# Attention stage of a four-layer graph network: the leaky input of the output projection added up on GpSimd, projected one unit later, and a stage opening without a barrier

## The chip, the cores and the metric

One core of a Trainium2 chip. The metric is the device time of one execution in microseconds (us), lower is better; the median of the timed runs counts. Engines are named as in the profile: PE (TensorE, matmul), DVE (VectorE), ACT (ScalarE), POOL (GpSimd), SP (SyncE, which issues the transfers). A matmul in fp32 appears as two instructions.

## What is computed

Four graph layers follow each other, each with a residual and a layer norm: hypergraph attention, multi-head graph attention, a causal step network, and a Chebyshev layer. The change is in the second one. x is 8 x 1024 x 64, the graph 1024 x 1024, and there are 8 heads of width 128:

```python
def gat_layer(x, graph, W, b):
    h = x @ W
    s = jnp.einsum('bnd,bmd->bnm', h, h) * graph
    s = jnp.where(s == 0.0, NEG_INF, s)
    a = jax.nn.softmax(s, axis=2)
    return jnp.einsum('bnm,bmd->bnd', a, h) + b
heads = jax.vmap(lambda W, b: gat_layer(flow_x, graph, W, b))(Wh, bh)
cat = jnp.moveaxis(heads, 0, 2).reshape(B, N, H * D)
x = jax.nn.leaky_relu(cat, negative_slope=0.01)
out = gat_layer(x, graph, W_out, b_out)
return jax.nn.leaky_relu(out, negative_slope=0.01)
```

and then x = layernorm(x + that).

## The kernel before

`multi_head_gat` walks over units: one (batch, head) or one (batch, "out") each, 64 head units and 8 out units. An out unit is the second attention, over the projected heads of a batch; it is placed among the heads of the next batch, behind its head 2 (`if h == 2`), and the last two stand at the end. The list `units` with its index u orders every engine; each engine has a loop over u and, within it, over i = 0 to 7, the eight row tiles of 128 x 1024 scores of the unit. In iteration u:

- PE makes the scores of tile i + 2 (`score`, L1198, of unit u, or of u + 1 for i = 6 and 7) into one of two PSUM buffers of two banks, which it may do once the tile before last is masked. Beside them it mixes unit u - 1 (`mix`, L1229, in five portions at i = 3 to 7, into all four banks of `ps_m`), projects the mixed values of unit u - 2 by the head's weights (`project`, L1237, i = 0, banks 0 and 1), makes the query of unit u + 1 (`product`, L1218, i = 1, banks 2 and 3), and projects u - 2 to the output's 64 columns (`project_out`, L1245, i = 2, bank 0).
- DVE masks tile i (`mask`, L1501: adds the fence, -1e16 where the graph has no edge, and takes the row's least value at once) and transposes tile i - 3 (`turn`, L1513).
- ACT takes the exponential of tile i (L1328) and scales tiles 3, 5 and 6 by the inverse sum (L1335). At i = 0 it takes the mixed values of u - 2 out of PSUM (`take`, L1344, two halves) and writes z, the head with its bias, to `cat` (`add_bias`, L1353, two halves); at i = 1 it writes 0.99 relu(-z) to `below` (`fall`, L1359, two halves) and copies the query (L1389), at i = 2 it copies the projected part (L1396).
- POOL makes the inverse sums (L1455), scales the other five tiles (L1461), and at i = 3 adds the part to the hidden values of the batch (`h_fold`, L1476).

The leaky relu is z + 0.99 relu(-z); its projection is made as the sum of two, in PSUM:

```python
def project_out(u):
    pe.wait_ge(e["g_biased"], 2 * heads(u) + 2)
    for q, source in enumerate((cat, below)):
        flat = source[:, :, :, :].rearrange("p t g n -> p (t g n)")
        for k in range(2):
            mm = nc.tensor.matmul(ps_m[k * C:(k + 1) * C, 0, :], w_out[:, units[u][1], :], ...
```

In some iterations (`X_AT`: the one of each batch's head 6) PE transposes the next batch's x at i = 1, ahead of the product (`fold_x`, L1205, bank 1, after both halves of fall), and ACT copies it (L1382). In others (`HIDDEN_AT`) PE transposes a batch's finished hidden values (L1252), which go to DRAM and come back in another layout for the out unit's mixing. After an out unit come `out_rows` (L1259, L1261), a leaky step on DVE (L1517) and a layer norm on POOL with two sums on DVE (L1522).

The stage opens with a block of its own: SP loads all weights and the graph (one transfer of 4 MB), PE and ACT make W W^T of each head (L1069 to L1082, `A_table`), DVE makes the fence of eight tiles (L1062); a barrier over all engines ends it. Then the main block loads x and begins.

## Time and profile before

| | us |
|---|---|
| Median of 3 timed runs | 3126.76 |
| Lowest and highest | 3122.89 and 3130.12 |
| The profiled execution's own time | 3131.33 |
| Its span, first to last instruction | 3129.5 |
| Attention stage in it | about 884 to 2522 |

The busy time of an engine is that of its instructions; waits are not in it. In the timeline a line is one instruction, or several alike merged (x4); brackets hold the idle time of the engine before it and who ended it. Matmul ends are modelled, so pitches from start to start are safer than lengths.

### The profile page before, as it was taken

How to read it: one execution, taken by the hardware profiler on the slowest of the kernel's cores; microseconds unless marked ns; L12 is line 12 of the kernel's file. 1: busy time of each engine (PE TensorE's matmuls, PEld its weight loads, DVE VectorE, ACT ScalarE, POOL GpSimd, SP SyncE). 2: the span in 40 equal slices, each digit the busy share in tenths (PEclk: the TensorE clock that was granted, in tenths of full speed). 3: DMA queues.
4: the chain of work that ended last, by engine and by line, in shares of the span. 5: the costliest groups of instructions: out<-in, count | busy, mean ns of one | idle time of the engine just before them, and what ended most of it. 6: DMA issues, size and time to landing. Idle time of an engine off the chain costs nothing. (4 is left out here: it accounts for less than half of the span.)

```text
span 3129.5 us, 66729 instructions
## 1 busy us (share of the span) xinstructions
PE 2721.4 (87%) x27839; PEld 1208.7 (39%) x27839; DVE 2423.5 (77%) x2730; ACT 1996.2 (64%) x2747; POOL 1861.3 (59%) x1413
## 2 busy tenths in 40 slices
PE   5878878878639999999999999999999759599997
PEld 3212222211114444444444444444444347374443
DVE  5898988889639889898899989899899511331998
ACT  3788888878527787887878878788788511120110
POOL 1688887888616677777776777767767523300000
PEclk7999999999869999999999999999999979789999
DMA  4000000000040020020200202002010130410000
GB/s 132 7 1 7 1 14 1 8 7 8 14 104 2 2 36 2 2 39 2 39 2 2 39 2 39 2 2 39 2 22 2 22 91 1 100 24 0 4 10 14
DMA packets 178838, 66.37 MB, mean 21 GB/s; under 512 B 164962, under 2 KB 174434, under 8 KB 178530
## 3 DMA queue, kind: packets, MB, share of 16 engines
q1 hardware_dynamic: 176946, 61.83, 9.7%
q8 instruction: 223, 3.65, 0.5%
q14 instruction: 85, 0.70, 0.1%
q10 hardware_dynamic: 1584, 0.20, 0.0%
HBM read 47.33 MB, written 14.68 MB: 20 GB/s over the span
## 5 line engine op out<-in xcount | busy, mean ns | idle before, releaser
L1501 DVE CUSTOM_DVE_ANT_0 g_tile<-g_ps_s,g_fence 128x1024 f32<-128x1024 f32 x576 | 705.2, 1225 | 165.3 <-PE g_ps_s L1198 105.1
L1513 DVE STREAM_TRANSPOSE g_turned<-g_tile 128x1024 f32<-128x1024 f32 x576 | 714.5, 1241 | 13.7 <-POOL g_tile L1461 12.5
L1461 POOL TENSOR_TENSOR g_tile<-g_tile,g_row_inv 128x1024 f32<-128x1024 f32 x360 | 681.7, 1894 | 28.3
L1328 ACT ACTIVATE g_tile<-g_tile,g_least 128x1024 f32<-128x1024 f32 x576 | 656.8, 1142 | 38.5 <-DVE g_least L1501 38.3
L333 POOL TENSOR_TENSOR h_weighted<-h_elu,h_coef 128x1024 f32<-128x1024 f32 x256 | 605.5, 2370 | 116.6 <-DVE h_elu L942 104.1
L1455 POOL TENSOR_TENSOR g_row_inv<-g_row_sum,g_minus_one 128x1 f32<-128x1 f32 x576 | 317.1, 554 | 467.2 <-ACT g_tile L1328 466.9
L1198 PE MATMUL g_ps_s<-g_x_fold,g_query 64*128 64x512 f32 x2048 | 578.7, 644 | 18.2 <-DVE g_least L1501 17.0
L1229 PE MATMUL g_ps_m<-g_turned,g_x_value 32*64 32x256 f32 x16384 | 524.4, 383 | 0.0
L1229 PEld LDWEIGHTS g_ps_m<-g_turned,g_x_value 32*64 32x64 f32 x16384 | 335.2, 131 | 286.2 <-issue 225.8
L546 PE MATMUL h_ps_c<-h_hT,h_pick 64*64 64x512 f32 x2048 | 287.0, 631 | 155.0 <-DVE h_shifted L917 154.7
L917 DVE SCALAR_TENSOR_TENSOR h_shifted<-h_ps_c,h_agg,h_beta 128x1024 f32<-128x1024 f32 x256 | 327.4, 1279 | 53.4 <-PE h_ps_c L546 45.8
L740 ACT ACTIVATE h_ps_e<-h_shifted,h_agg 128x1024 f32<-128x1024 f32 x256 | 285.4, 1115 | 76.5 <-DVE h_elu L942 76.0
L737 ACT ACTIVATE h_reluv<-h_shifted,h_agg 128x1024 f32<-128x1024 f32 x256 | 293.4, 1146 | 60.2 <-DVE h_shifted L917 54.0
L942 DVE SCALAR_TENSOR_TENSOR h_elu<-h_ps_e,h_reluv 128x1024 f32<-128x1024 f32 x256 | 312.6, 1221 | 22.4 <-ACT h_ps_e L740 6.2
L1335 ACT ACTIVATE g_tile<-g_tile,g_row_inv 128x1024 f32<-128x1024 f32 x216 | 246.7, 1142 | 64.6 <-POOL g_row_inv L1455 64.6
L1198 PEld LDWEIGHTS g_ps_s<-g_x_fold,g_query 64*128 64x128 f32 x2048 | 162.8, 188 | 274.6 <-DVE g_least L1501 162.7
L1921 POOL TENSOR_TENSOR k_rstd<-k_var,k_minus_half 128x8 f32<-128x8 f32 x8 | 13.1, 1638 | 366.6 <-DVE k_var L2126 366.6
L2026 PE MATMUL k_ps_a<-k_pool_w,k_gT 128*128 128x512 f32 x512 | 230.2, 593 | 0.0
L1344 ACT ACTIVATE g_mixed<-g_ps_m 128x512 f32<-128x512 f32 x144 | 78.2, 595 | 190.1 <-PE g_ps_m L1229 190.1
L546 PEld LDWEIGHTS h_ps_c<-h_hT,h_pick 64*64 64x64 f32 x2048 | 54.0, 133 | 361.0 <-DVE h_shifted L917 335.5
L557 PE MATMUL h_ps_g<-h_weighted,h_collect 128*32 128x512 f32 x1024 | 145.6, 644 | 10.1 <-POOL h_weighted L333 10.1
L2063 ACT ACTIVATE k_gT<-k_ps_b 128x256 f32<-128x256 f32 x64 | 24.4, 381 | 175.4 <-PE k_ps_b L2016 175.4
(343 smaller groups left out, 3186.7 us busy)
## 6 DMA issues: line engine op xcount, KB each, us to landing
g_x_value<-x SPq DMA_DIRECT2D x32, 256.0 KB, 6.2
g_h_value<-g_hidden SPq DMA_DIRECT2D x32, 256.0 KB, 5.5
h_weighted<-in_adj SPq DMA_DIRECT2D x8, 512.0 KB, 10.8
adjT<-h_adjT SPq DMA_DIRECT2D x8, 512.0 KB, 6.0
g_graph<-in_adj SPq DMA_DIRECT2D x1, 4096.0 KB
c_adjT<-adjT SPq DMA_DIRECT2D x1, 4096.0 KB, 14.4
k_adjT<-adjT SPq DMA_DIRECT2D x1, 4096.0 KB
h_x_rows<-in_x SPq DMA_DIRECT2D x10, 256.0 KB, 3.8
```

The lines of the kernel that those rows point to most:

```text
L333: nc.gpsimd.tensor_tensor(weighted[turn % (2 * QUADS)][:, :], elu1[turn % 2][:, :], coef[p % 2][:, :], ALU.mult).then_inc(e["h_w_ready"], 1)
L546: mm = nc.tensor.matmul(ps_c[lane(k), half_cols(m)], pick[lane(m), feature(turn), :], hT[p % 2][k][lane(m), :], start=True, stop=True, til ...
L737: nc.scalar.activation(reluv[turn % 2][:, :], shifted[turn % 3][:, :], ACT.Relu, bias=at).then_inc(e["h_relu_ready"], 1)
L917: nc.vector.scalar_tensor_tensor(shifted[turn % 3][:, :], ps_c[:, :], agg[p % 2][:, feature(turn):feature(turn) + 1], beta[p % 2][:, :], A ...
L942: nc.vector.scalar_tensor_tensor(elu1[turn % 2][:, :], ps_e[:, :], 1.0, reluv[turn % 2][:, :], ALU.min, ALU.add).then_inc(e["h_elu_ready"], 1)
L1198: mm = nc.tensor.matmul(ps_s[n % 2][:, r * HN:(r + 1) * HN], query[index(u) % 2][half, i * P:(i + 1) * P], score_rhs(u)[half, :], start=Tr ...
L1229: mm = nc.tensor.matmul(ps_m[k * C:(k + 1) * C, g, 0:NT * ROWS], value(u)[rows, m, :], turned[index(u) % 2][rows, m, :, :].rearrange("p t ...
L1328: nc.scalar.activation(tile[k][:, :], tile[k][:, :], ACT.Exp, bias=least[k][:, :], scale=-1.0, accum_out=row_sum[k][:, :]).then_inc(e["g_p ...
L1455: nc.gpsimd.tensor_tensor(row_inv[k][:, :], row_sum[k][:, :], minus_one[:, :], ALU.pow).then_inc(e["g_inverted"], 1)
L1461: nc.gpsimd.tensor_tensor(tile[k][:, :], tile[k][:, :], row_inv[k][:, :].broadcast_to([P, N]), ALU.mult).then_inc(e["g_scaled_pool"], 1)
L1501: nc.vector.tensor_tensor_reduce(out=tile[k][:, :], in0=ps_s[n % 2][:, :], in1=fence[:, i, :], scale=1.0, scalar=-LOWEST, op0=ALU.add, op1 ...
L1513: nc.vector.transpose(turned[index(u) % 2][:, :, i, :], tile[n % SLOTS][:, :].rearrange("p (m n) -> p m n", n=ROWS)).then_inc(e["g_turned" ...
```

## The change

It has five parts, all in `multi_head_gat`.

1. POOL adds `cat` into `below` at i = 5 of the iteration in which they were written (`g_joined`). `project_out` then multiplies `below` alone, and does so one iteration later, at i = 0 behind `project`, into bank 2. The last head of all (`at_once`) keeps the two products and its old place.
2. `product` moves from i = 1 to i = 2, behind one more score, and waits until the part of u - 3 is copied out of bank 2. On ACT the copy of the part moves ahead of the exponential of tile 2, and the query copy behind it.
3. `add_bias` waits for the add of the unit before, `fall` for its project_out.
4. The out units move behind head 3 of the next batch, and `HIDDEN_AT` one iteration later.
5. The block of the opening and its barrier go. Its work stands at the head of each engine's program in the main block. Transfers: the head weights first, then x, then the graph in eight transfers with their own semaphores and the value layout of x between the second and the third, then biases and output weights. DVE makes the fence of tile i right before mask i of unit 0, and b_below before the last one.

```diff
-        setup = events(bank, "g_loaded g_zeroed g_ident_ready g_ident2_ready g_graph_zero "
...
-
-            @block.sync
-            def _(sp):
-                for k in range(2):
-                    half = slice(k * C, (k + 1) * C)
-                    sp.dma_start(w_head[half, :, :], io["L1_gnn_Wh"].rearrange("h c d -> c h d")).then_inc(e["g_loaded"], 16)
-                sp.dma_start(graph[:, :, :], io["adj"].rearrange("(t p) m -> p t m", p=P)).then_inc(e["g_loaded"], 16)
-                sp.dma_start(w_out[:, :, :], io["L1_gnn_W_out"].rearrange("(h d) c -> d h c", d=HC)).then_inc(e["g_loaded"], 16)
-                sp.dma_start(b_head[:, :], io["L1_gnn_bh"].rearrange("h d -> d h"),
-                             allow_slow_non_contiguous=True).then_inc(e["g_loaded"], 16)
-                sp.dma_start(b_rows[:, :], io["L1_gnn_b_out"].rearrange("(o c) -> o c", o=1)).then_inc(e["g_loaded"], 16)
-                sp.wait_ge(e["g_loaded"], 16 * 6)
-
-            @block.gpsimd
...
-                nc.vector.tensor_tensor(ident2[:, :], ident[:, 0:C], ident[:, C:2 * C], ALU.add).then_inc(e["g_ident2_ready"], 1)
-                dve.wait_ge(e["g_ident2_ready"], 1)
-                nc.vector.tensor_scalar(A_table[:, HEADS, :].rearrange("p (k c) -> p k c", c=C),
-                                        ident2[:, :].unsqueeze(1).broadcast_to([P, 2, C]), -1.0, None, ALU.mult)
-                dve.wait_ge(e["g_loaded"], 16 * 6)
-                nc.vector.tensor_scalar(b_below[:, :], b_head[:, :], -0.99, None, ALU.mult)
-                for t in range(NT):
-                    nc.vector.tensor_scalar(fence[:, t, :], graph[:, t, :], 0.0, -MASKED, ALU.is_equal, ALU.mult).then_inc(e["g_fence_ready"], 1)
-
-            @block.tensor
...
-                if h == 2 and 1 <= b < BATCH - 1:
+                if h == 3 and 1 <= b < BATCH - 1:
                     units.append((b - 1, "out"))
         units.append((BATCH - 2, "out"))
...
+        def at_once(u):
+
+            return is_head(u) and not real(u + 2)
+
+        def later(u):
+            return is_head(u) and real(u + 2)
+
+        def joins(u):
+            return sum(1 for w in range(u) if later(w))
+
         BY_ACT = (3, 5, 6)
...
         X_AT = {place(b, HEADS - 1) - 1: b + 1 for b in range(BATCH - 1)}
         X_AT[-1] = 0
-        HIDDEN_AT = {place(b, HEADS - 1) + 3: b for b in range(BATCH)}
...
                                      x_in[b].rearrange("(m p) c -> p m c", p=ROWS)).then_inc(e["g_v_loaded"], 16)
 
-                load_x(0)
+                for k in range(2):
+                    half = slice(k * C, (k + 1) * C)
+                    sp.dma_start(w_head[half, :, :], io["L1_gnn_Wh"].rearrange("h c d -> c h d")).then_inc(e["g_w_loaded"], 16)
+                for f in range(2):
+                    sp.dma_start(x_rows[0][:, :, f, :], x_in[0].rearrange("(f j p) c -> f p j c", f=2, p=P)[f]).then_inc(e["g_x_loaded"], 16)
+                for t in range(NT):
+                    sp.dma_start(graph[:, t, :], io["adj"][t * P:(t + 1) * P, :]).then_inc(e[f"g_graph_loaded{t}"], 16)
+                    if t == 1:
+                        for g in range(GROUPS):
+                            sp.dma_start(x_value[0][g * ROWS:(g + 1) * ROWS, :, :],
+                                         x_in[0].rearrange("(m p) c -> p m c", p=ROWS)).then_inc(e["g_v_loaded"], 16)
+                sp.dma_start(b_head[:, :], io["L1_gnn_bh"].rearrange("h d -> d h"),
+                             allow_slow_non_contiguous=True).then_inc(e["g_b_loaded"], 16)
+                sp.dma_start(w_out[:, :, :], io["L1_gnn_W_out"].rearrange("(h d) c -> d h c", d=HC)).then_inc(e["g_b_loaded"], 16)
+                sp.dma_start(b_rows[:, :], io["L1_gnn_b_out"].rearrange("(o c) -> o c", o=1)).then_inc(e["g_b_loaded"], 16)
                 for b in range(1, BATCH + 1):
 
                     if b < BATCH:
...
-                def project_out(u):
-                    pe.wait_ge(e["g_biased"], 2 * heads(u) + 2)
-                    for q, source in enumerate((cat, below)):
+                def project_out(u, into):
+                    if at_once(u):
+                        pe.wait_ge(e["g_biased"], 2 * heads(u) + 2)
+                    else:
+                        pe.wait_ge(e["g_joined"], joins(u) + 1)
+                    if u == 0:
+                        pe.wait_ge(e["g_b_loaded"], 48)
+                    sources = (cat, below) if at_once(u) else (below,)
+                    for q, source in enumerate(sources):
                         flat = source[:, :, :, :].rearrange("p t g n -> p (t g n)")
                         for k in range(2):
-                            mm = nc.tensor.matmul(ps_m[k * C:(k + 1) * C, 0, :], w_out[:, units[u][1], :], flat[:, k * HN:(k + 1) * HN],
-                                                  start=(q == 0), stop=(q == 1), tile_position=(0, k * C))
+                            mm = nc.tensor.matmul(ps_m[k * C:(k + 1) * C, into, :], w_out[:, units[u][1], :], flat[:, k * HN:(k + 1) * HN],
+                                                  start=(q == 0), stop=(q == len(sources) - 1), tile_position=(0, k * C))
                     mm.then_inc(e["g_part_ready"], 1)
...
+                    wT = tile[0][:, h * P:(h + 1) * P]
+                    mm = nc.tensor.matmul(ps_s[1][:, h * P:(h + 1) * P], wT, wT, start=True, stop=True)
+                mm.then_inc(e["g_A_ready"], 1)
+                pe.wait_ge(e["g_A_copied"], 1)
+                for u in range(-1, LAST + 4):
                     done = 0
                     for i in range(NT):
                         ahead, tile_ahead = (u, i + 2) if i + 2 < NT else (u + 1, i + 2 - NT)
@@ -1271,20 +1254,24 @@
                         if i == 0 and is_head(u - 2):
                             project(u - 2, 0)
                             project(u - 2, 1)
+                        if i == 0 and later(u - 3):
+                            if real(u - 2):
+                                pe.wait_ge(e["g_taken"], 2 * index(u - 2) + 2)
+                            project_out(u - 3, 2)
                         if i == 1:
                             if u in X_AT:
                                 if is_head(u - 2):
                                     pe.wait_ge(e["g_biased"], 2 * heads(u - 2) + 2)
                                 fold_x(X_AT[u])
-                            if is_head(u - 2) and not real(u):
-                                project_out(u - 2)
+                            if at_once(u - 2):
+                                project_out(u - 2, 0)
+                        if i == 2:
                             if real(u + 1):
                                 if real(u - 2):
                                     pe.wait_ge(e["g_taken"], 2 * index(u - 2) + 2)
+                                if later(u - 3):
+                                    pe.wait_ge(e["g_part_copied"], heads(u - 3) + 1)
                                 product(u + 1)
...
                                     pe.wait_ge(e["g_part_copied"], heads(u - 2) + 1)
+                                if later(u - 3):
...
+                        act.wait_ge(e["g_b_ready"], 1)
                     if k == 0 and heads(u) >= 1:
-                        act.wait_ge(e["g_part_ready"], heads(u))
+                        if at_once(u - 1):
+                            act.wait_ge(e["g_part_ready"], heads(u))
+                        else:
+                            act.wait_ge(e["g_joined"], joins(u))
                     nc.scalar.activation(cat[:, :, 2 * k:2 * k + 2, :].rearrange("p t g n -> p t (g n)"),
                                          ps_m[:, k, :].rearrange("p (t x) -> p t x", t=NT),
                                          ACT.Identity, bias=b_head[:, h:h + 1]).then_inc(e["g_above"], 1)
 
+                def keep_part(u, bank_of):
+                    act.wait_ge(e["g_part_ready"], heads(u) + 1)
+                    if heads(u) >= 1:
+                        act.wait_ge(e["g_hidden"], heads(u))
+                    nc.scalar.activation(part[:, :], ps_m[:, bank_of, :], ACT.Copy).then_inc(e["g_part_copied"], 1)
+
...
                 def fall(u, k):
                     h = units[u][1]
+                    if k == 0 and heads(u) >= 1:
+                        act.wait_ge(e["g_part_ready"], heads(u))
                     nc.scalar.activation(below[:, :, 2 * k:2 * k + 2, :].rearrange("p t g n -> p t (g n)"),
...
                                 nc.scalar.activation(x_fold[X_AT[u] % 2][:, :], ps_m[:, BANK_X, :], ACT.Copy).then_inc(e["g_x_folded"], 1)
-                            if is_head(u - 2) and not real(u):
-                                act.wait_ge(e["g_part_ready"], heads(u - 2) + 1)
-                                act.wait_ge(e["g_hidden"], heads(u - 2))
-                                nc.scalar.activation(part[:, :], ps_m[:, 0, :], ACT.Copy).then_inc(e["g_part_copied"], 1)
+                            if later(u - 3):
+                                keep_part(u - 3, 2)
+                            if at_once(u - 2):
+                                keep_part(u - 2, 0)
+                        if i == 2:
                             if real(u + 1):
                                 act.wait_ge(e["g_query_ready"], index(u + 1) + 1)
                                 nc.scalar.activation(query[index(u + 1) % 2][:, :].rearrange("p (r n) -> p r n", r=2), ps_m[:, 2:4, :],
                                                      ACT.Copy).then_inc(e["g_query_copied"], 1)
-                        if i == 2:
-                            if is_head(u - 2) and real(u):
-                                act.wait_ge(e["g_part_ready"], heads(u - 2) + 1)
-                                if heads(u - 2) >= 1:
...
+                pool.wait_ge(e["g_half_ready"], 3)
+                def gather(u):
+                    b, h = units[u]
+                    pool.wait_ge(e["g_part_copied"], heads(u) + 1)
+                    if h == 0:
+                        nc.gpsimd.tensor_copy(h_fold[b % 2][:, :], part[:, :]).then_inc(e["g_hidden"], 1)
+                    else:
+                        pool.wait_ge(e["g_hidden"], heads(u))
+                        nc.gpsimd.tensor_tensor(h_fold[b % 2][:, :], h_fold[b % 2][:, :], part[:, :], ALU.add).then_inc(e["g_hidden"], 1)
+
                 for u in range(-1, LAST + 4):
                     for i in range(NT):
                         if real(u):
                             invert(u, i)
                             if i not in BY_ACT:
                                 normalise(u, i)
-                        if i == 3 and is_head(u - 2):
-                            b, h = units[u - 2]
-                            pool.wait_ge(e["g_part_copied"], heads(u - 2) + 1)
-                            if h == 0:
-                                nc.gpsimd.tensor_copy(h_fold[b % 2][:, :], part[:, :]).then_inc(e["g_hidden"], 1)
-                            else:
-                                pool.wait_ge(e["g_hidden"], heads(u - 2))
-                                nc.gpsimd.tensor_tensor(h_fold[b % 2][:, :], h_fold[b % 2][:, :], part[:, :], ALU.add).then_inc(e["g_hidden"], 1)
+                        if i == 3 and later(u - 3):
+                            gather(u - 3)
+                        if i == 3 and at_once(u - 2):
+                            gather(u - 2)
+                        if i == 5 and later(u - 2):
+                            pool.wait_ge(e["g_biased"], 2 * heads(u - 2) + 2)
+                            nc.gpsimd.tensor_tensor(below[:, :, :, :], below[:, :, :, :], cat[:, :, :, :], ALU.add).then_inc(e["g_joined"], 1)
                         if i == 6 and is_out(u - 2):
                             norm(u - 2, 0)
                         if i == 2 and is_out(u - 3):
...
+                    def raise_fence(t):
+                        dve.wait_ge(e[f"g_graph_loaded{t}"], 16)
+                        nc.vector.tensor_scalar(fence[:, t, :], graph[:, t, :], 0.0, -MASKED, ALU.is_equal, ALU.mult).then_inc(e["g_fence_ready"], 1)
+
...
                         for i in range(NT):
+                            if u == 0:
+                                raise_fence(i)
+                                dve.wait_ge(e["g_fence_ready"], i + 1)
+                            if u == 0 and i == NT - 1:
+                                dve.wait_ge(e["g_b_loaded"], 48)
```

## Rows read from the trace of the kernel before

**Rows 1.** The page: busy time, share of the span, instructions of each engine
```profile
PE 2721.4 (87%) x27839; PEld 1208.7 (39%) x27839; DVE 2423.5 (77%) x2730; ACT 1996.2 (64%) x2747; POOL 1861.3 (59%) x1413
```

**Rows 2.** Windows: length, busy time (instructions) of PE, weight load, DVE, ACT, POOL; granted clock; DMA
```profile
984.01:1005.12 21.11, 20.82 (x306) 9.27 (x308) 19.30 (x25) 17.39 (x28) 14.94 (x14) 1.00 0.01 2
...
1199.79:1219.99 20.20, 19.82 (x312) 10.35 (x314) 18.79 (x23) 15.08 (x24) 14.69 (x14) 1.00 0.01 3
1219.99:1242.32 22.33, 21.15 (x306) 9.18 (x308) 20.19 (x27) 17.61 (x27) 19.00 (x21) 1.00 0.01 2
1242.32:1267.60 25.28, 23.28 (x310) 10.09 (x312) 21.57 (x28) 17.98 (x28) 16.75 (x15) 0.93 0.01 1
```

**Rows 3.** Timeline of a plain unit: start, length, engine, line, operation, count [idle before]
```profile
984.01 1.09 ACT L1344 ACTIVATE g_mixed<-g_ps_m 128x512 f32<-128x512 f32 x2 [3.00 <-PE g_ps_m L1229]
...
986.81 1.13 PE L1198 MATMUL g_ps_s<-g_x_fold,g_query 64*128 64x512 f32 x4
...
987.77 1.02 PE L1218 MATMUL g_ps_m<-g_x_fold,g_A_table 64*128 64x512 f32 x4
...
988.64 1.25 ACT L1359 ACTIVATE g_below<-g_ps_m,g_b_below 128x512 f32<-128x512 f32 x2
...
989.77 1.03 ACT L1389 ACTIVATE g_query<-g_ps_m 128x1024 f32<-128x1024 f32 x1
...
989.94 1.08 PE L1245 MATMUL g_ps_m<-g_cat,g_w_out 128*64 128x512 f32 x4 [0.29 <-ACT g_below L1359]
...
990.68 1.16 ACT L1328 ACTIVATE g_tile<-g_tile,g_least 128x1024 f32<-128x1024 f32 x1
...
991.81 1.13 PE L1198 MATMUL g_ps_s<-g_x_fold,g_query 64*128 64x512 f32 x4
...
991.92 0.60 ACT L1396 ACTIVATE g_part<-g_ps_m 128x512 f32<-128x512 f32 x1
...
992.87 1.55 PE L1229 MATMUL g_ps_m<-g_turned,g_x_value 32*64 32x256 f32 x48
...
995.95 1.23 DVE L1501 CUSTOM_DVE_ANT_0 g_tile<-g_ps_s,g_fence 128x1024 f32<-128x1024 f32 x1
...
1003.55 1.23 DVE L1501 CUSTOM_DVE_ANT_0 g_tile<-g_ps_s,g_fence 128x1024 f32<-128x1024 f32 x1
```

**Rows 4.** Timeline of an iteration that folds x, PE
```profile
1248.25 0.66 PE L1205 MATMUL g_ps_m<-g_ident,g_x_rows 128*128 128x128 f32 x4 [2.00 <-ACT g_below L1359]
...
1248.84 2.08 PE L1218 MATMUL g_ps_m<-g_x_fold,g_A_table 64*128 64x512 f32 x4
```

**Rows 5.** Tiles and lines over the run: ns min/median/max, first and last start
```profile
L1501 DVE CUSTOM_DVE_ANT_0 g_tile<-g_ps_s,g_fence x576: 1209/1225/1227, 922.2 to 2486.8; 128x1024 f32<-128x1024 f32 x192
...
L333 POOL TENSOR_TENSOR h_weighted<-h_elu,h_coef x256: 2332/2372/2392, 89.7 to 841.2; 128x1024 f32<-128x1024 f32 x128
...
L1517 DVE SCALAR_TENSOR_TENSOR g_y<-g_y x8: 649/2157/2159, 1211.3 to 2509.7; 128x512 f32<-128x512 f32 x8
...
L1062 DVE TENSOR_SCALAR g_fence<-g_graph x8: 683/684/686, 901.7 to 905.9; 128x1024 bf16<-128x1024 f32 x8
```

**Rows 6.** Opening of the stage, timeline; then two lines of the transfers (KB, us to landing)
```profile
883.65 1.34 SPq L1037 DMA_DIRECT2D g_w_head<-in_L_gnn_Wh  x2
...
901.67 1.97 PE L1069 MATMUL g_ps_s<-g_ident,g_w_head 128*128 128x128 f32 x8 [33.41 <-DMA g_b_rows<-in_L_gnn_b_out]
...
908.57 1.02 ACT L1082 ACTIVATE g_A_table<-g_ps_s 128x1024 f32<-128x1024 f32 x1 [3.87 <-PE g_ps_s L1074]
...
915.12 1.11 PE L1205 MATMUL g_ps_m<-g_ident,g_x_rows 128*128 128x128 f32 x4 [6.58 <-DMA g_x_rows<-x]
...
922.24 1.23 DVE L1501 CUSTOM_DVE_ANT_0 g_tile<-g_ps_s,g_fence 128x1024 f32<-128x1024 f32 x1 [15.61 <-PE g_ps_s L1198]
...
k_pool_w<-in_L_gnn_weights_pool SPq DMA_DIRECT2D x4, 256.0 KB, 11.8
...
h_x_rows<-in_x SPq DMA_DIRECT2D x10, 256.0 KB, 3.8
```

More of the change, by code:

```diff
@@ L1128, in multi_head_gat @@
         X_AT[-1] = 0
-        HIDDEN_AT = {place(b, HEADS - 1) + 3: b for b in range(BATCH)}
+        HIDDEN_AT = {place(b, HEADS - 1) + (3 if b == BATCH - 1 else 4): b for b in range(BATCH)}
         def score_rhs(u):
@@ L1361, in fall @@
                                          ACT.Relu, bias=b_below[:, h:h + 1], scale=-0.99).then_inc(e["g_biased"], 1)
-                for u in range(-1, LAST + 3):
+                act.wait_ge(e["g_wT_ready"], 1)
+                nc.scalar.activation(tile[0][:, :], ps_s[0][:, :], ACT.Copy).then_inc(e["g_wT_copied"], 1)
+                act.wait_ge(e["g_A_ready"], 1)
+                nc.scalar.activation(A_table[:, 0:HEADS, :], ps_s[1][:, :].rearrange("p (h d) -> p h d", d=P),
+                                     ACT.Copy, scale=-1.0).then_inc(e["g_A_copied"], 1)
+                for u in range(-1, LAST + 4):
                     for i in range(NT):
```

64 lines of the change are left out of this document (26 added, 38 removed).

## Prediction

> **What bounds the kernel now.** I began with the busy shares of the whole span [rows 1]: TensorE (PE) and VectorE (DVE) lead and neither is full, so the answer has to come stage by stage. The change touches only the attention stage, from about 884 to 2522 us, so I took stretches of it [rows 2]. A plain head unit lasts 21.11 us. PE is busy for 20.82 of them and DVE for 19.30, ScalarE (ACT) for 17.39, GpSimd (POOL) for 14.94. By these shares PE looks like the limit. The timeline of one unit [rows 3] says more. DVE's masks start 2.53 us apart when nothing holds them (995.95 to 1003.55 is three of them), so eight tiles are 20.27 us of DVE: its own floor, 0.84 below the unit. What sets 21.11 is a loop of ACT and PE. ACT takes the mixed values (984.01), does the bias and the -0.99 relu (the two "fall" copies, from 988.64). When the second has ended, PE starts project_out at 989.94, is done with it at 991.81 (1.87 us), does one score (1.06 us), and only then the next mixing may start, at 992.87: 8.86 us after the take. From there PE alternates mixing and scores without a gap until the next take, 12.25 us. 8.86 + 12.25 = 21.11.
>
> So a unit gets shorter by what comes out of those 8.86 us, and not by PE work removed elsewhere; and it can't go below 20.27.
>
> Three iterations in nine differ [rows 2]: the one that finishes an "out" unit (20.20), the next, with its normalisation (22.33), and the one that folds the next batch's x (25.28). The last is the worst: PE waits 2.00 us for fall before its transposes, and the granted clock falls: the product behind them takes 2.08 us where a plain one takes 1.02 [rows 3, 4].
>
> **Part 1: half of project_out goes, a POOL add comes.** Of the eight matmul instructions (1.87 us) four stay, half of that, 0.93. The add reads two full 128x1024 operands. The nearest row is the first stage's product of two such tiles, 2.37 us [rows 5]. POOL goes from 14.94 to 17.3 us of some 20.8, so it has room. The add stands at tile 5, where POOL has no multiply, and what queues behind it is the inversion for tile 6, some 2.4 us late. ACT's scaling of tile 6 waits for that, and ACT has 3.00 us of idle before the take [rows 3]; I reckon 1.3 of them left, as the masks also come later. VectorE turns tile 6 only 2.5 us later still. Cost on the path: 0; bound 0 to 2.37 a unit.
>
> **Part 2: the new order.** Now project_out of unit u-3 stands right behind the two projections, ahead of the score for tile 3. That score starts 0.93 later than at 986.81, so that mask 3 starts 0.93 later. This is a shift, not a loss each time: DVE's 20.27 must fit between one mask 3 and the next, and does while the loop is longer. Product(u+1) moves behind the score for tile 4 and waits for the copy of part, since both use bank 2. The ACT chain after fall is then, by the starts and lengths of [rows 3]: part at 989.77, where the query copy started before, 0.60; product on PE 1.02; query copy 1.03; a hand-over of 0.05 three times (fall ended at 989.89, PE started at 989.94). 989.77 + 0.60 + 1.02 + 1.03 + 0.15 = 992.57. The exponential of tile 2 (990.68 before) fits in while PE makes the product. Mixing may start 0.30 earlier than 992.87: a plain unit becomes 20.81. PE gets some 0.8 us of idle, and 0.93 us less matmul buys only 0.30. There are 49 units of this kind or near it: 49 x 0.30 = 14.7 us.
>
> **Part 3: the fold iterations.** The one in the first batch has head units on both sides. PE waits for fall again, but project_out now fills part of that wait: 1.1 us of idle instead of 2.00. An idle of 1.2 us in all left the clock at full in the 22.33 us stretch [rows 2], so I take it as held. The chain is as above plus one x_fold copy with the transposes ahead, 1.35: 22.2 us for 25.3, a gain of 3.1. In the other six the move of the "out" unit by one head puts fold and normalisation into one iteration, and unit u-3 is "out", so nothing fills the wait: 2 us idle, slow clock. I estimate the three iterations as 20.8 (plain), 21.4 (20.20 plus 0.93 of project_out and 0.3 of waiting), and 24.1 (20.8 + 0.8 for the fold copy, 1.9 for the slow clock on score and product, each doubled, 0.6 for the normalisation): 66.3 against 67.8, six times 1.5 = 9.0. Bounds: three times 20.27 plus the 2.16 of the leaky step [rows 5], 63.0, so 29 in all; and nothing gained.
>
> **Part 4: the opening.** Before, PE starts its transposes at 901.67, when the last of all loads (4.8 MB) is in; the A table is written at 909.59; then comes a barrier, and only then x is loaded; the fold starts at 915.12 and the first mask at 922.24 [rows 6]. After, only the head weights are waited for. They are first in the queue at 883.65; 256 KB loads landed in 3.8 to 11.8 us [rows 6]; I take 6 for the pair, 890. Then 7.9 us of the same transposes, copies and products, and 7.1 from fold to mask: 905.1, 17 us earlier. Against it, the fence is no longer made under that chain: seven of its eight pieces (0.684 us and a hand-over, 0.73) [rows 5] now stand between the masks of unit 0, where DVE is the limit: 5.0 us. They can also be held up by POOL: the leaky step, a DVE instruction over two operands in SBUF that needs 0.649 us alone, took 2.157 in the median beside POOL's multiplies [rows 5], 1.5 more. Were all five pieces of tiles 3 to 7 held that long, it would be 7.5; by the order of tiles most of them start when POOL is between multiplies, and I take 2.2 (bounds 0 and 7.5). Net: 17.0 - 5.0 - 2.2 = 9.8. With the loads' bounds (2.2 earlier, 5.8 later) and these, -1 to 14. The graph's tiles are in time: 4.8 MB came in 18.0 us before [rows 6], the 1.25 MB of x that now go between them take 4.7 more, 906.4, and the last piece isn't needed before 920.
>
> The Trainium skill has a rule on this, on the page "SBUF — State Buffer", section "Who interferes with whom": a VectorE instruction in a two-port mode, or with two SBUF inputs, and a GpSimd one that reads SBUF exclude each other for a whole instruction; a VectorE instruction with one SBUF input at most is left alone. The leaky row agrees with its first half. If fence pieces are of the excluded kind and each met a fresh multiply, the opening would gain 4.5 and the sum would be 30.8 in place of 36.1; by its second half the add of part 1 costs mask and turn nothing.
>
> **Part 5: the tail.** For the last head PE does the previous head's half project_out first, and fall waits for it: 0.5 us later (estimate, between 0 and 0.93). New memsets and the other moved waits lie under the opening's loads.
>
> **Sum.** 14.7 + 3.1 + 9.0 + 9.8 - 0.5 = 36.1 us. The profiled execution took 3131.3 us with a span of 3129.5; the median of the timed runs is 3126.8. From the latter: 3090.7.
>
> **The rivals.**
> *DVE is the only bound.* If ACT's chain has more slack than I found, every plain unit falls to 20.27: 49 x 0.84 = 41, the triples give up to 28.8, the first fold 5, the opening 10 to 14: 85 to 89 us, 3038 to 3042. For it: DVE's masks run at 2.53 whenever free. Against: the chain after fall is strictly serial, and the query copy must follow part.
> *The loop doesn't shorten.* 0.30 is a small difference of large terms; an extra wait on ACT eats it. Then only opening and folds are left: 3127 - 13 = 3114.
> *GpSimd's add blocks DVE* (other side). If mask or turn stands still for the 2.37 us, a unit becomes 22.64, 63 times 1.53 = 96 more, less 13 for opening and fold: 3210. It decides from about 1.05 us blocked per add (0.84 of slack, and 13/63). Against: the mask's 576 durations lie between 1209 and 1227 ns though POOL multiplies beside most of them [rows 5].
> *The clock falls in every unit* (other side). PE now idles before product. Were it to fall as in the fold iteration, product and score would cost 1.0 more each, the unit would be 22.8, 49 times 1.7 = 83: 3127 + 83 - 13 = 3197. It decides from 0.27 a unit on. Against: the 22.33 us stretch held 1.2 us of idle and kept 1.00, and the gap that I expect before product is 0.6.
>
> **How the numbers follow.** My case 0.70 (3075 to 3106), DVE alone 0.10, loop not shortened 0.10, the add 0.05, the clock 0.05. The range holds the first and third and leaves out the others, 0.20 in all: 3058 to 3118. It reaches well beyond my case's own range because the bounds of fold and opening add up to some 30 us. A difference of 0.2% (6 us) is what can be told from no change. Faster: my case, DVE alone, and six tenths of the third, 0.86; same 0.04; slower 0.10.
>
> **What would show it.** Plain units 20.8 apart from take to take (20.3: the first rival; 21.1: the second; above 22: the last two). Mixing starting 8.6 us after the take. The join 2.37 us and mask and turn unchanged. A first mask near 905, and fence pieces of up to 2 us in unit 0. PE's granted clock 1.00 in plain units and below it in six fold iterations. I'd be wrong above all if ACT's take waited for something other than the mixing, or if the head weights landed late.

## The result

| | before | changed |
|---|---|---|
| median | 3128.44 us (4 runs, 3122.89 to 3131.00) | 3101.32 us (4 runs, 3097.98 to 3106.66) |
| ratio to before, 95% interval | | 0.992 [0.9906, 0.9933] |
| profiled execution: time, span | 3131.3, 3129.5 | 3097.98, 3096.2 |

The change makes the kernel 27 us faster, where 36 were forecast. The time lies in the range and in the likeliest case's own range (3075 to 3106), but the sum behind it is made of terms that missed in both directions. The two profiled executions are 33.3 us of span apart, more than the medians: before's (3131.3) is longer than any of its four runs, the changed kernel's is the lowest of its four.

From one taking of the mixed values to the next (L1344 before, L1335 after) the 33.3 us divide as follows. The first stage ended 2.0 earlier in this trace, which isn't the change. "Near-plain" are the second iteration and the seven that store a finished batch.

| stretch | forecast gain, us | in the traces, us |
|---|---|---|
| opening, stage start to first take: 79.26 to 63.26 | 9.8 | 16.0 |
| plain units: 21.10 or 21.11 to 21.11 or 21.12, a few 21.21 | 14.7 with the next row | -0.8 |
| near-plain: 21.10 to 20.42 once, 21.69 to 21.53 seven times | | 1.8 |
| first fold: 25.25 to 22.50 | 3.1 | 2.75 |
| six triples, 67.8 to 64.43 in four of them | 9.0 | 13.7 |
| tail: last head unit 22.20 to 23.94, 0.4 in the rest of it | -0.5 | -2.1 |
| sum | 36.1 | 31.35 |

The page of the changed kernel, which answers to [rows 1], and from its groups the new add:

```profile
PE 2672.9 (86%) x27587; PEld 1201.2 (39%) x27587; DVE 2413.5 (78%) x2730; ACT 2002.8 (65%) x2747; POOL 2011.7 (65%) x1476
...
L1493 POOL TENSOR_TENSOR g_below<-g_below,g_cat 128x1024 f32<-128x1024 f32 x63 | 149.7, 2377 | 0.0
```

PE has shed 48.5 us and GpSimd has taken 150 on. Neither number is near 27: the shares don't tell what the change is worth.

Windows of the changed kernel, columns as in [rows 2]: a plain unit, the first fold, then a triple's second and third iteration ("out", and fold with normalisation), and at the end the same "out" iteration of a later batch.

```profile
986.45:1007.57 21.12, 20.04 (x302) 9.21 (x304) 19.13 (x25) 17.51 (x28) 17.29 (x15) 1.00 0.01 3
1028.68:1051.18 22.50, 20.89 (x306) 9.55 (x308) 20.26 (x27) 18.00 (x29) 17.24 (x15) 1.00 0.01 2
...
1199.41:1220.68 21.27, 21.08 (x316) 10.39 (x318) 20.27 (x28) 15.58 (x24) 16.61 (x15) 1.00 0.01 3
1220.68:1242.72 22.04, 19.61 (x302) 9.35 (x304) 18.65 (x24) 17.73 (x27) 17.92 (x18) 1.00 0.01 1
1582.51:1605.40 22.89, 22.70 (x316) 10.79 (x318) 20.73 (x28) 15.56 (x24) 16.63 (x15) 0.93 0.01 2
```

Against [rows 2]: in the plain unit PE is busy 0.78 less and the unit is as long as ever. So PE was not what set it, as forecast, but neither did the chain that sets it get shorter. The timeline of that unit, against [rows 3], says where the 0.30 went:

```profile
986.45 1.09 ACT L1335 ACTIVATE g_mixed<-g_ps_m 128x512 f32<-128x512 f32 x2 [2.45 <-PE g_ps_m L1194]
...
989.25 1.08 PE L1216 MATMUL g_ps_m<-g_below,g_w_out 128*64 128x512 f32 x4
...
991.08 1.25 ACT L1363 ACTIVATE g_below<-g_ps_m,g_b_below 128x512 f32<-128x512 f32 x2
...
992.22 0.60 ACT L1357 ACTIVATE g_part<-g_ps_m 128x512 f32<-128x512 f32 x1
...
992.91 1.13 PE L1183 MATMUL g_ps_m<-g_x_fold,g_A_table 64*128 64x512 f32 x4 [0.67 <-issue]
...
994.08 1.02 ACT L1399 ACTIVATE g_query<-g_ps_m 128x1024 f32<-128x1024 f32 x1
...
995.31 1.55 PE L1194 MATMUL g_ps_m<-g_turned,g_x_value 32*64 32x256 f32 x48 [0.41 <-issue]
```

Part is copied 5.77 after the take, 5.76 by my reckoning. From there: part 0.60, hand-over 0.09, product 1.13, hand-over 0.04, query copy 1.02, hand-over 0.21. 5.77 + 3.09 = 8.86, to the hundredth what it was before. I had 1.02 for the product and 0.15 for the three hand-overs; they took 1.13 and 0.34. These 0.30 are the whole gain.

The opening of the changed kernel, against [rows 6]:

```profile
881.65 1.34 SPq L1110 DMA_DIRECT2D g_w_head<-in_L_gnn_Wh  x2
...
887.02 1.97 PE L1240 MATMUL g_ps_s<-g_ident,g_w_head 128*128 128x128 f32 x8 [20.79 <-DMA g_w_head<-in_L_gnn_Wh]
...
893.92 1.02 ACT L1370 ACTIVATE g_A_table<-g_ps_s 128x1024 f32<-128x1024 f32 x1 [3.87 <-PE g_ps_s L1245]
...
895.00 0.66 PE L1169 MATMUL g_ps_m<-g_ident,g_x_rows 128*128 128x128 f32 x4 [1.11 <-ACT g_A_table L1370]
...
896.35 1.13 PE L1183 MATMUL g_ps_m<-g_x_fold,g_A_table 64*128 64x512 f32 x4 [0.69 <-ACT g_x_fold L1391]
...
899.90 1.23 DVE L1528 CUSTOM_DVE_ANT_0 g_tile<-g_ps_s,g_fence 128x1024 f32<-128x1024 f32 x1 [8.21 <-PE g_ps_s L1162]
...
904.79 1.37 DVE L1517 TENSOR_SCALAR g_fence<-g_graph 128x1024 bf16<-128x1024 f32 x1
...
914.52 1.10 DVE L1517 TENSOR_SCALAR g_fence<-g_graph 128x1024 bf16<-128x1024 f32 x1
...
921.30 1.23 DVE L1528 CUSTOM_DVE_ANT_0 g_tile<-g_ps_s,g_fence 128x1024 f32<-128x1024 f32 x1
```

The weights are there 5.4 us after the stage's start; the forecast's 890 put them at 6.35. The first mask comes 18.25 after the start; before it was 38.59 [rows 6]. That is 20.3 earlier for a forecast of 17.0. Most of the surplus: fold to mask takes 4.9 instead of 7.1, as PE makes the transposes in 0.66 and the product in 1.13, where before the former took 1.11 and the latter 2.08. The granted clock was 1.00 in that stretch and 0.50 in the same stretch before. The next unit's first mask (921.30) comes 21.4 after; before, it came 16.85 after. So the fence pieces cost 4.55 of the 20.3, not the 7.2 of the forecast. Only the two pieces shown took long, the rest 0.65 to 0.69. Both started while a multiply of GpSimd was running, and ended 0.55 us after it each. In turn GpSimd's small inversions, 0.55 alone, took 0.79 to 1.08 where they met a fence piece. GpSimd in that stretch:

```profile
903.73 1.89 POOL L1465 TENSOR_TENSOR g_tile<-g_tile,g_row_inv 128x1024 f32<-128x1024 f32 x1
...
908.51 1.06 POOL L1459 TENSOR_TENSOR g_row_inv<-g_row_sum,g_minus_one 128x1 f32<-128x1 f32 x1
...
913.17 1.89 POOL L1465 TENSOR_TENSOR g_tile<-g_tile,g_row_inv 128x1024 f32<-128x1024 f32 x1
```

Tiles of the changed kernel, against [rows 5]:

```profile
L1528 DVE CUSTOM_DVE_ANT_0 g_tile<-g_ps_s,g_fence x576: 1209/1225/1227, 899.9 to 2453.2; 128x1024 f32<-128x1024 f32 x192
...
L1540 DVE STREAM_TRANSPOSE g_turned<-g_tile x576: 1201/1241/1247, 907.4 to 2458.6; 128x1024 f32<-128x1024 f32 x192
...
L1517 DVE TENSOR_SCALAR g_fence<-g_graph x8: 650/689/1374, 891.0 to 918.0; 128x1024 bf16<-128x1024 f32 x8
```

None of 576 masks took longer than 1227 ns with 63 adds of 2377 ns beside them.

The iteration that folds x, PE alone, where [rows 4] had 2.08:

```profile
1226.61 0.66 PE L1169 MATMUL g_ps_m<-g_ident,g_x_rows 128*128 128x128 f32 x4 [2.00 <-ACT g_below L1363]
1227.20 1.13 PE L1162 MATMUL g_ps_s<-g_x_fold,g_query 64*128 64x512 f32 x4
1228.16 1.02 PE L1183 MATMUL g_ps_m<-g_x_fold,g_A_table 64*128 64x512 f32 x4
```

The same 2.00 us of idle as before, and behind it the full clock. That holds for five of the six such iterations; in the sixth the clock fell, and it took 23.60 instead of 22.04:

```profile
1611.33 1.12 PE L1169 MATMUL g_ps_m<-g_ident,g_x_rows 128*128 128x128 f32 x4 [2.00 <-ACT g_below L1363]
1612.38 2.08 PE L1162 MATMUL g_ps_s<-g_x_fold,g_query 64*128 64x512 f32 x4
```

The kernel before has the reverse exception. In six of its seven fold iterations the clock fell (25.24 to 25.28 us); in the seventh it held, with the same idle, and the iteration took 23.61:

```profile
1638.26 0.66 PE L1205 MATMUL g_ps_m<-g_ident,g_x_rows 128*128 128x128 f32 x4 [2.00 <-ACT g_below L1359]
1638.85 1.13 PE L1218 MATMUL g_ps_m<-g_x_fold,g_A_table 64*128 64x512 f32 x4
```

So where the clock fell on one side only, some 1.6 us of a comparison of fold iterations are the clock's.

### The profile page after: what moved, and what is told of

The parts are those of the page before. It is cut to its first block and busy times, and to the rows that moved or that the text cites. A ratio compares the mean times of both kernels' runs of the same rounds, so it can differ in the third digit from the quotient of the medians.

```text
span 3096.2 us, 66367 instructions
## 1 busy us (share of the span) xinstructions
PE 2672.9 (86%) x27587; PEld 1201.2 (39%) x27587; DVE 2413.5 (78%) x2730; ACT 2002.8 (65%) x2747; POOL 2011.7 (65%) x1476
## 5 line engine op out<-in xcount | busy, mean ns | idle before, releaser
L1528 DVE CUSTOM_DVE_ANT_0 g_tile<-g_ps_s,g_fence 128x1024 f32<-128x1024 f32 x576 | 705.3, 1225 | 164.1 <-PE g_ps_s L1162 95.4
L1162 PE MATMUL g_ps_s<-g_x_fold,g_query 64*128 64x512 f32 x2048 | 567.7, 639 | 11.3 <-DVE g_least L1528 10.2
L1194 PEld LDWEIGHTS g_ps_m<-g_turned,g_x_value 32*64 32x64 f32 x16384 | 343.5, 131 | 305.9 <-issue 264.0
L1335 ACT ACTIVATE g_mixed<-g_ps_m 128x512 f32<-128x512 f32 x144 | 78.2, 595 | 178.2 <-PE g_ps_m L1194 178.2
L1493 POOL TENSOR_TENSOR g_below<-g_below,g_cat 128x1024 f32<-128x1024 f32 x63 | 149.7, 2377 | 0.0
## 6 DMA issues: line engine op xcount, KB each, us to landing
h_weighted<-in_adj SPq DMA_DIRECT2D x8, 512.0 KB, 10.2
```

What stands on the lines that cost most here:

```text
L1162: mm = nc.tensor.matmul(ps_s[n % 2][:, r * HN:(r + 1) * HN], query[index(u) % 2][half, i * P:(i + 1) * P], score_rhs(u)[half, :], start=Tr ...
L1194: mm = nc.tensor.matmul(ps_m[k * C:(k + 1) * C, g, 0:NT * ROWS], value(u)[rows, m, :], turned[index(u) % 2][rows, m, :, :].rearrange("p t ...
L1528: nc.vector.tensor_tensor_reduce(out=tile[k][:, :], in0=ps_s[n % 2][:, :], in1=fence[:, i, :], scale=1.0, scalar=-LOWEST, op0=ALU.add, op1 ...
```

## The experiments

Each ratio is to the kernel before, run on the same chip; an edit is shown against the changed kernel unless said otherwise.

**1. The wait for the query copy moved behind the others.** PE's queue had it ahead of the waits for bias and part.

```diff
-                                if real(u + 1):
-                                    pe.wait_ge(e["g_query_copied"], index(u + 1) + 1)
...
+                                if real(u + 1):
+                                    pe.wait_ge(e["g_query_copied"], index(u + 1) + 1)
```

> The changed kernel, with one wait moved: ahead of the mixing, PE now waits for the query copy last of all and no longer ahead of two or three waits that are long met. In the changed kernel mixing starts 0.21 us after the query copy ends, and 8.86 us after the take, as before the change. Theory (the hand-over after the query copy is lengthened by the waits standing behind it in PE's queue): the gap falls to about 0.1, a plain unit from 21.12 to about 21.0, some 5 to 8 us in all, so about 3093 us. Rival (the gap is the array's own start after an idle, weight loads among it): gap and time as in the changed kernel, 3098 to 3101.

Measured: 3094.41 us, ratio 0.9904 [0.9887, 0.9920]; plain units 21.05. The end of the chain in its timeline:

```profile
992.44 1.02 ACT L1399 ACTIVATE g_query<-g_ps_m 128x1024 f32<-128x1024 f32 x1
...
993.61 1.55 PE L1194 MATMUL g_ps_m<-g_turned,g_x_value 32*64 32x256 f32 x48 [0.35 <-ACT g_query L1399]
```

From the copy's end (993.46) to the mixing it takes 0.15 instead of 0.21; I had expected 0.1. Waits that stand behind the one that is met last cost 0.06 of a plain unit. That is 2.9 us in the 41 plain units of the trace; the seven units that store a batch took 0.10 more each (21.64), for which I have no reason. The intervals of the two ratios overlap, so the unit's length is the proof and not the ratio. The other 0.10 over what I had reckoned stays, and so does the longer product.

**2. ACT's order: part ahead of fall, query copy right behind it.** If the loop ACT, PE, ACT sets the unit, taking part and an exponential out of it must bring the unit down to DVE's floor.

```diff
+                        if i == 1 and later(u - 3):
+                            keep_part(u - 3, 2)
                         if i == 1 and is_head(u - 2):
                             fall(u - 2, 0)
                             fall(u - 2, 1)
...
-                            if later(u - 3):
-                                keep_part(u - 3, 2)
                             if at_once(u - 2):
                                 keep_part(u - 2, 0)
+                            if real(u + 1) and not at_once(u - 2):
+                                copy_query(u + 1)
```

(copy_query is the wait and the activation that stood at i == 2; after an "out" unit it stays there.)

> The changed kernel, with ACT's order changed and nothing else: the copy of the projected part stands ahead of the two copies of the -0.99 relu, and the query copy right behind them, ahead of the exponential of tile 2. Theory (a unit is the ACT chain from the take to the start of mixing, plus 12.25): the product on PE no longer follows the relu copies but runs beside them, the chain falls from 8.86 to about 7.7, the loop to 19.9, and VectorE's floor of 20.27 takes over: plain units of 20.3 to 20.5, 35 to 50 us less than the changed kernel, about 3055. Rival 1 (PE's own work or its waits set 21.1): units stay above 21, within 5 us of the changed kernel. Rival 2 (the later exponential of tile 2 makes VectorE wait for GpSimd's scaling): units of 20.7 or more, with idle before the turns.

Measured: 3085.99 us, ratio 0.9876 [0.9859, 0.9892]. Its plain unit as a window, then the chain in it:

```profile
982.76:1003.03 20.27, 19.96 (x302) 9.00 (x304) 19.12 (x25) 17.62 (x28) 16.63 (x16) 1.00 0.01 3
```

```profile
982.76 1.08 ACT L1335 ACTIVATE g_mixed<-g_ps_m 128x512 f32<-128x512 f32 x2 [0.71 <-PE g_ps_m L1194]
...
988.39 1.02 PE L1183 MATMUL g_ps_m<-g_x_fold,g_A_table 64*128 64x512 f32 x4
...
989.72 1.13 PE L1162 MATMUL g_ps_s<-g_x_fold,g_query 64*128 64x512 f32 x4 [0.31 <-DVE g_least L1533]
...
990.78 1.55 PE L1194 MATMUL g_ps_m<-g_turned,g_x_value 32*64 32x256 f32 x48
```

The unit is 20.27 long, the floor that the prediction read off DVE. The mixing starts 8.02 after the take, PE now waits for a mask and no longer for ACT, and the product, with no idle ahead of it, takes 1.02 again. This is the strongest proof of the mechanism. But 35 to 50 us were expected, and by the ratios it was 14. The 41 plain units did gain 35.7 in the trace. The triples gave 15.8 of that back: 66.5 in the first batch and 68.0 to 68.2 in the others, where the changed kernel has 64.43 undisturbed. The seven near-plain units (21.73 for 21.54) gave back 1.4, and the last iteration 3.9, at a slower clock (see experiment 3). In the first batch the "out" iteration went to 22.39, the one with fold and normalisation to 23.89. In the other five the latter took 25.54 to 25.58, as the clock fell behind the fold's 2.00 us of idle. DVE's waits in the latter:

```profile
1224.69 1.25 DVE L1545 STREAM_TRANSPOSE g_turned<-g_tile 128x1024 f32<-128x1024 f32 x1 [1.88 <-POOL g_tile L1470]
1227.68 0.69 DVE L1554 TENSOR_REDUCE g_var<-g_sq 128x8 f32<-128x512 f32 x1 [1.74 <-POOL g_sq L1442]
```

GpSimd had waited 3.46 us for ACT's exponential of that tile, which stands behind the query copy now; its multiply is late, the transpose waits 1.88 for the multiply, and the reduction 1.74 for a square that queues behind both. In the changed kernel the reduction waited 1.35 and the transpose not at all.

**2b. Part early, the query copy left where it was.**

> The changed kernel with only the first half of that: the copy of the part ahead of the relu copies, the query copy left behind the exponential of tile 2. Theory (the ACT chain alone sets the loop): product is ready before ACT asks, so ACT runs take, exponentials, bias, part, relu, query without a gap, 8.43 to the query copy's end and 8.64 to mixing: units of 20.9, 8 to 14 us less than the changed kernel. Rival (the query copy's own place matters little, the wait for product was all): as fast as with both moves.

Measured: 3095.12 us, ratio 0.9897 [0.9880, 0.9913]; plain units 20.87. Of experiment 2's 0.85 a unit, 0.25 comes from part and 0.60 from the query copy. By the ratios 7 us came of the 12 which 0.25 a unit gives. In its trace the iteration with fold and normalisation took 23.5 to 23.7 in five of six, again at the slower clock, and the last iteration 34.6.

**3. Only the new opening, on the kernel before.**

> The kernel before with the new opening only (no block and barrier, transfers in the new order, fence pieces between the masks of unit 0); add, projection and out units as before. Theory (the opening gives its 16.0 us by itself, as read from the stage's begin to the first take in both traces: 79.3 and 63.3): 16 us below the kernel before, 3112. Rival (part of the opening's gain is only a shift that later units of the old kernel lose again at their first fold): 8 to 12 us.

Measured: 3114.20 us, ratio 0.9959 [0.9944, 0.9973], 12.8 us; the interval reaches from 8 to 18 and so takes in both the theory's 16 and nearly all of the rival's 8 to 12. Stage start to first take is 61.80 for 79.26, 17.5 less, and the units are as before, so nothing of it is lost again later. In this trace the last iteration took 34.57 for 30.73, at a granted clock of 0.70 for 0.83. Over all the traces it took 30.7, 33.0 or 34.6, also in kernels that don't differ there; what decides it stays open.

**4. The old opening put back into the changed kernel.**

> The changed kernel with the old opening put back (its own block, the barrier, all loads awaited). Theory (opening and rest add up): 16 us slower than the changed kernel, 3114 to 3117, that is 11 to 13 us below the kernel before; its takes from the second unit on are spaced as in the changed kernel. Rival (the fence pieces in unit 0 cost as much as the barrier gave, and the rest is what gained): as fast as the changed kernel.

Measured: 3119.59 us, ratio 0.9973 [0.9962, 0.9983] (9 runs). 0.9973 - 0.992 is 16.6 us for the opening, give or take 5 by the two intervals, and 8.5 us are left for all else, with units as in the changed kernel. In its trace stage start to first take is 77.76, only 14.5 more than the changed kernel's 63.26, where experiment 3 gave 17.5: the new order of a unit shortens the first take by 1.5 behind the old opening and lengthens it by 1.5 behind the new one. Stage start to first take of experiments 3 and 4, as windows of their own kernels:

```profile
882.58:944.38 61.80, 42.22 (x370) 18.99 (x372) 43.21 (x59) 31.59 (x45) 30.25 (x31) 0.76 0.58 125
```

```profile
881.35:959.11 77.76, 44.12 (x370) 20.23 (x372) 42.74 (x60) 31.26 (x44) 28.20 (x31) 0.68 0.43 99
```

PE's mean clock rises from 0.68 to 0.76 along with the opening: less of it passes while PE is slow.

**5. GpSimd's add made twice.** If the add blocks DVE, or its queue is full, doubling it must show in every unit.

```diff
+                            nc.gpsimd.tensor_tensor(below[:, :, :, :], below[:, :, :, :], cat[:, :, :, :], ALU.add).then_inc(e["g_same"], 1)
+                            pool.wait_ge(e["g_same"], joins(u - 2) + 1)
```

> The changed kernel with GpSimd's add made twice in a row (z is added twice, so the values projected are those of 2z + 0.99 relu(-z)); 63 more adds of 2.4 us. Theory (GpSimd has room behind tile 5; ACT waits 2.24 us for the mixing before its take and the scaling of tile 6 is released 2.4 us later): the take is late by 0.2 to 0.5 us a unit, 10 to 30 us more in all. Rival 1 (the add shuts VectorE out): masks or turns longer than 1.25 us and 60 us or more. Rival 2 (room for both): no difference.

Measured: 3120.94 us, ratio 0.9973 [0.9961, 0.9985] (10 runs). Plain units stay at 21.12, masks at 1210/1225/1227 ns, transposes at 1203/1241/1248. What it costs, 16.6 us by the ratios, falls in the iteration with fold and normalisation (23.31 for 22.04) and in the one behind it (23.1 for 21.12), and in the tail. The first row is ACT's scaling of a tile in the former, the second DVE's transpose in the latter:

```profile
1242.17 1.15 ACT L1326 ACTIVATE g_tile<-g_tile,g_row_inv 128x1024 f32<-128x1024 f32 x1 [2.65 <-POOL g_row_inv L1459]
...
1247.80 1.25 DVE L1542 STREAM_TRANSPOSE g_turned<-g_tile 128x1024 f32<-128x1024 f32 x1 [1.81 <-POOL g_tile L1465]
```

I had expected the take to be late by 0.2 to 0.5 in every unit; in a plain one ACT does wait 2.5 us for an inversion behind the adds, and the unit keeps its length. So even two adds are free in a plain unit, and where GpSimd also normalises, the second one is too many; whether the first costs something there no run shows. This is a cost through GpSimd's queue and not through a port.

**6. x folded two heads earlier.** This takes fold and normalisation apart again.

```diff
-        X_AT = {place(b, HEADS - 1) - 1: b + 1 for b in range(BATCH - 1)}
+        X_AT = {place(b, HEADS - 1) - 3: b + 1 for b in range(BATCH - 1)}
```

> The changed kernel with the fold of the next x moved two heads ahead, so that it no longer falls into the iteration that normalises an out unit and has no half projection to fill PE's wait. By the prediction, that coincidence cost some 2 us in each of six batches (slow clock 1.9, normalisation 0.6): 10 us less. By the trace of the changed kernel, in which that iteration takes only 22.04 and the granted clock stays at 1.00: the fold then lengthens a plain unit to 22.5 and nothing is gained, within 3 us of the changed kernel.

Measured: 3094.50 us, ratio 0.9893 [0.9876, 0.9909]. The three iterations are 22.45, 21.27 and 20.42, which is 64.14 where the changed kernel has 64.43 undisturbed. Putting both into one iteration therefore cost almost nothing. By the ratios it is 8 us faster than the changed kernel, with intervals that touch; 3 were expected at most. Three of the changed kernel's iterations at the slow clock, 4.75 us together, are missing in this trace; that they are missing because of the edit isn't shown (experiment 1, which leaves the fold alone, has none of them either).

**7. Experiments 1, 2 and 6 together.**

> The changed kernel with the part copied early, the query copy right behind the relu copies, the query wait last, and the fold two heads earlier. If VectorE's floor is what is left, it is the fastest, 3045 to 3060; the wait and the fold then add little to the early part, since both lie in the ACT and PE loop that no longer sets the unit.

Measured: 3075.20 us (3072.76 to 3077.02), ratio 0.9826 [0.9810, 0.9843]. This beats both kernels, and is slower than the 3045 to 3060 that were expected. The iterations around the end of a batch:

```profile
1174.73:1197.19 22.46, 20.62 (x306) 9.55 (x308) 19.21 (x25) 18.00 (x30) 17.23 (x16) 1.00 0.01 1
1197.19:1219.56 22.37, 21.29 (x316) 10.37 (x317) 21.22 (x29) 15.58 (x25) 17.61 (x16) 1.00 0.01 3
1219.56:1240.66 21.10, 18.82 (x298) 9.01 (x300) 18.39 (x24) 17.02 (x27) 17.49 (x17) 1.00 0.01 2
```

They sum to 65.93; the same three take 20.19 + 22.39 + 25.56 = 68.14 in most batches of experiment 2. With ACT's loop short, the place of the fold does matter: 2.2 us a batch, of which 1.7 is the clock that fell in experiment 2 and held here behind 1.48 us of idle.

## Why the prediction was right or wrong

**What bounds a unit: right.** Half of project_out went from PE and the unit stayed at 21.12; ACT's order alone took it to 20.27, DVE's floor (experiment 2).

**Part 2, the plain unit: wrong, 14.7 us forecast and none got.** Of the 49 units counted as plain or near it, only the eight near-plain ones gained, 1.8 together, and the others lost 0.8. The failed step is the term "1.02 for the product, 0.05 three times for a hand-over". Both values were read elsewhere: a product that follows other matmuls without a gap, and a start behind 0.29 us of idle whose wait has no other behind it. In the new order PE stands idle ahead of the product and of the mixing, and there it took 1.13, 0.09 and 0.21. Experiment 1 shows that 0.06 of the last is the place of the wait. Experiment 2 shows that the product is 1.02 again once nothing is idle ahead of it. What makes the remaining 0.10 stays open. The rival "the loop doesn't shorten" named this very danger and had a chance of 0.10; for the units it was right. Its time of 3114 was too long, since it priced opening and folds as I did.

**Part 1, the add: right.** 2.377 us for 2.37, and a plain unit loses nothing by it; the rival in which it blocks DVE fell (experiment 5: masks and transposes unchanged even at twice the adds). The Trainium skill, page "SBUF — State Buffer", section "Who interferes with whom", says that a VectorE instruction with one SBUF input at most, outside the two-port modes, is left alone by GpSimd; the 576 masks agree. Its other half, that a two-port instruction and a GpSimd read shut each other out, fits two fence pieces of seven (1.37 and 1.10 us for 0.69), each of which ended 0.55 us after the multiply that it had met.

**Part 3, the folds: direction right, one step wrong.** First fold 2.75 for 3.1. The triples gained 3.4 each where undisturbed, for 1.5. The failed step is "2 us idle, slow clock". The idle came, 2.00 us, and in five of six the clock stayed at full, so that the 1.9 wasn't paid (22.04 for my 24.1); in the one where it fell the iteration took 23.60. Against the one triple of the kernel before in which the clock held (66.13) the gain is 1.7, close to the 1.5. So of the 13.7 us some 10.2 are the change's order of work, and 3.5 are the clock, which fell in five of six triples before and cost 4.75 us in the two triples where it was low after. Over the traces of all ten kernels, it fell behind 25 of 50 folds with 2.00 us of idle ahead, and behind none of 20 with 0.99 or 1.48. It fell in 11 of 14 with the old order of a unit, in 4 of 24 with the new one (the changed kernel and experiments 1, 4 and 5), and in 10 of 12 with part early; why is open. The changed kernel also has slow spots with no idle ahead: in the window from 1582.51 the clock is 0.93 with PE busy 22.70 of 22.89 us. The rival in which the clock falls in every unit fell: 0.67 us of idle ahead of each product left it at 1.00.

**Part 4, the opening: mechanism right, too small: 9.8 forecast, 16.0 in the traces, 16.6 by experiment 4 and 12.8 by experiment 3.** The chain of loads, table and first mask came as forecast, but the mask was there 18.25 after the start instead of 21.45. 2.2 of these 3.2 lie between fold and mask, where PE was at full clock already (0.66 and 1.13 for 1.11 and 2.08), a term that I had taken over as it was at the lower level; 1.0 lies in the weights' landing (5.37 for 6.35). The trace of experiment 4 gives 14.5 and that of experiment 3 17.5; the two ratios agree with all of these within their intervals. The pieces between the masks cost 4.55 instead of 7.2. I had taken 5.0 and 2.2 for them: the two held pieces account for 1.1 (0.68 and 0.41 over the usual 0.69), which leaves 3.45 for seven pieces instead of 5.0.

**Part 5, the tail: right in sign, 0.5 forecast and 2.1 paid.** Fall does wait for the previous head's project_out, but PE makes both that and the last head's projections at the slow clock, behind 2.43 us of idle (before, 0.76 us stood there and the projections took 1.98). The wait is 1.23 us. Timeline of the tail of the changed kernel, where a plain unit has 1.98 and 1.08 on PE:

```profile
2415.36 2.42 PE L1202 MATMUL g_ps_m<-g_mixed,g_w_head 128*128 128x512 f32 x4 [2.43 <-ACT g_mixed L1335]
...
2417.72 1.98 PE L1216 MATMUL g_ps_m<-g_below,g_w_out 128*64 128x512 f32 x4
...
2419.74 1.26 ACT L1363 ACTIVATE g_below<-g_ps_m,g_b_below 128x512 f32<-128x512 f32 x2 [1.23 <-PE g_ps_m L1216]
```

**The sum.** The misses, -13.7 in the plain units with the near-plain ones, +6.2 in the opening, +4.7 in the triples (3.5 of it the clock), -0.35 and -1.6, add up to -4.75 us of 36.1. That the total was so near is luck: misses of opposite sign. The other 4.2 us down to the measured 27 stand in no stage; the two traces are that much further apart than the medians.

## What to carry to other kernels

Where a gain is a small difference of a long serial chain (here 0.30 of 8.86 us), price each link as it will be in the new order: an engine that was running and now idles ahead of a link starts it later and runs it longer, and a few hundredths a link are the whole gain. Ask what stands in the loop that needn't: here not the matmuls taken out but the order of three copies on ACT decided the unit. And when one loop gets short, look at the odd iterations next, as they take back what the plain ones give (35.7 us in the plain units of experiment 2, 14 in all).

## What the runs showed of the hardware that was not expected

- A product of four instructions takes 1.13 us behind an idle stretch of 0.67 us, and 1.02 when it follows a score without a gap; a score of the same size took 1.13 also without any idle, behind the projection with its other shape (986.81 in [rows 3]). And PE starts 0.15 us after the end of the copy that it waits for if that wait is the last in its queue, and 0.21 if others follow it.
- 2.00 us of PE idle before a fold were followed by the lower clock level (a product or score of up to 2.08 us) 25 times and by the upper (1.02 or 1.13) 25 times, in most kernels by both; 0.99 to 1.48 us of idle at the same place were never followed by the lower one in 20 cases. In the window at 1582.51 it was low for a while with no idle ahead of it.
- A fence piece that turns 128x1024 fp32 into bf16 on VectorE in 0.69 us was stretched to 1.37 and 1.10 in two cases of seven, those that started inside a multiply of GpSimd; each ended some 0.55 us after it. GpSimd's inversion of 128 values, 0.55 us alone, took 0.79 to 1.08 beside such pieces.
